# Adding semantic scores on TensorE as two float32r parts instead of three bfloat16 parts

### What is the reference?

```python
text_probs = softmax(einsum('bqc,bkc->bqk', q, k_text) * scale)
q_sem = einsum('bqk,bkc->bqc', text_probs, text)
sem = einsum('bqc,bnc->bqn', q_sem, ip) * scale
fused = scores + SEM_SCALE * sem[:, None, :, :]     # the same sem for all heads
ip_probs = softmax(fused) * spatial_mask            # layer 0 only
out = (text_out + ip_out) @ Wout + bout + residual
```

### What was edited?

The semantic scores are kept as two float32 numbers: the value with its low 12 bits cleared, and the rest. They are read by TensorE as float32r, with an identity in float32r, in two matmuls for each of the halves 1, 3 and 5. Only the upper 512 columns are split, as no matmul reads the lower ones; the float32 copy of all 1024 columns stays for the additions. The splitting needs ScalarE only for the float32 copy, VectorE for two operations, and GpSimd not at all. The parts are stored and loaded in one transfer each.

```diff
-    sem_k_dram = nc.dram_tensor("sem_k_dram", (B, P, PARTS, KC * S), BF16, kind="Internal").ap()
+    sem_k_dram = nc.dram_tensor("sem_k_dram", (B, P, 2, L), F32, kind="Internal").ap()
...
+        id_r = sb("id_r", [P, P], F32R)
...
-        sem_k_first = sb("sem_k", [P, PARTS, KC * S], BF16)
+        sem_k = [sb(f"sem_k{i}", [P, 2, L], F32R) for i in range(2)]
...
-        UNITS = ["k0", "krem", "q", "k1", "s0", "s1"]
+        UNITS = ["k0", "krem", "q", "k1"]
...
-                        sp.dma_start(sem_k_dram[b, :, :, h * L:(h + 1) * L], src).then_inc(done, 16)
...
+                sp.wait_ge(dve_prep.sem, dve_prep.at(b, dve_job["s1_low"]))
+                sp.dma_start(sem_k_dram[b], sem_k_out).then_inc(sem_k_stored.sem, 16)
+                sp.dma_start(sem_k32_dram[b], sem_k32_out).then_inc(sem_k32_stored.sem, 16)
...
-                    for p in range(PARTS):
-                        mm = pe.matmul(o[:, :], id_b[:, :], sem_k[slot][:, p, part * L:(part + 1) * L],
-                                       start=False, stop=(p == PARTS - 1), skip_group_check=True)
+                    for p in range(2):
+                        mm = pe.matmul(o[:, :], id_r[:, :], sem_k[slot][:, p, :],
+                                       start=False, stop=(p == 1), skip_group_check=True)
...
                     copy("s32", sem_k32_out[:, h * L:(h + 1) * L], bank_of(f"s{h}"))
-                    high_part(4 + h)
...
-                for u in range(4, 6):
-                    take_rest(u)
+
+                dve.wait_ge(act_prep.sem, act_prep.at(b, act_job["s1_32"]))
+                dve.wait_ge(sem_k_stored.sem, sem_k_stored.at(b, 0))
+                dve.tensor_single_scalar(sem_k_out[:, 0, :].bitcast(I32), bank_of("s1").bitcast(I32), HIGH,
+                                         ALU.bitwise_and).then_inc(dve_prep.sem, 1)
+                dve.wait_ge(dve_prep.sem, dve_prep.at(b, dve_job["s1_high"]))
+                dve.tensor_tensor(sem_k_out[:, 1, :], bank_of("s1"), sem_k_out[:, 0, :], ALU.subtract)\
+                    .then_inc(dve_prep.sem, 1)
```

More of the change, by code:

```diff
@@ L15 @@
 BF16 = mybir.dt.bfloat16
+F32R = mybir.dt.float32r
+I32 = mybir.dt.int32
 ACT = mybir.ActivationFunctionType
@@ L56 @@
 VW = 32
+HIGH = -4096
 IPC = 9
@@ L146, in build @@
         parts = [flat[:, u * half:(u + 1) * half].bitcast(BF16).rearrange("p (a b) -> p a b", a=PARTS)
-                 for u in range(6)]
-        rest = [flat[:, 6 * half + u * L:6 * half + (u + 1) * L] for u in range(6)]
+                 for u in range(len(UNITS))]
+        split_end = len(UNITS) * (half + L)
+        rest = [flat[:, len(UNITS) * half + u * L:len(UNITS) * half + (u + 1) * L] for u in range(len(UNITS))]
+        sem_k_out = flat[:, split_end:split_end + 2 * L].rearrange("p (a k) -> p a k", a=2)
         ctx_slot = [ctx_sb[:, :, :], sums[:, 0:2 * L // S, :].rearrange("p a b -> p (a b)").rearrange(
@@ L156, in build @@
         yT = x_sb
-        sem_k32_out = flat[:, 6 * (half + L):6 * (half + L) + KC * S]
+        sem_k32_out = flat[:, split_end + 2 * L:split_end + 2 * L + KC * S]
         sem_q_out = fused[:, :].bitcast(F32).rearrange("p (t k) -> p t k", t=QT)
@@ L163, in build @@
                  .rearrange("p (t k) -> p t k", t=QT)]
-        sem_k = [sem_k_first[:, :, :], wk_sb[:, :, :, :].rearrange("p a b c -> p (a b c)").bitcast(BF16)
-                 .rearrange("p (a b) -> p a b", a=PARTS)]
         sem_k32 = [sem_k32_first[:, :], wv_sb[:, :, :, :].rearrange("p a b c -> p (a b c)")[:, 0:KC * S]]
@@ L199, in build @@
         products = Signal(sem("products"), 16)
[L200 to L203, removed]
+        act_prep = Signal(sem("act_prep"), 18)
+        dve_prep = Signal(sem("dve_prep"), 17)
+        split_done = Signal(sem("split_done"), len(UNITS))
+        unit_stored = [Signal(sem(f"stored_{u}"), k, 16) for u, k in zip(UNITS, (3, 6, 6, 3))]
+        sem_k_stored = Signal(sem("sem_k_stored"), 1, 16)
         sem_q_stored = Signal(sem("sem_q_stored"), 1, 16)
         sem_k32_stored = Signal(sem("sem_k32_stored"), 1, 16)
-        prep_signals = [*ctx_in, *x_in, products, act_prep, dve_prep, split_done, sem_q_stored, sem_k32_stored, *unit_stored]
+        prep_signals = [*ctx_in, *x_in, products, act_prep, dve_prep, split_done, sem_q_stored, sem_k32_stored, sem_k_stored, *unit_stored]
         kq_in = [Signal(sem(f"kq_in{g}"), 2, 16) for g in range(NG)]
@@ L246, in build @@
         pool_signals = [*([s_pooled] if POOLED else []), split_done, m_split, v_placed, joined, res_biased, q1_split]
-        dma_signals = [*ctx_in, *x_in, *unit_stored, sem_q_stored, sem_k32_stored, *kq_in, m_row_in, sem_q_in, sem_k_in,
+        dma_signals = [*ctx_in, *x_in, *unit_stored, sem_q_stored, sem_k32_stored, sem_k_stored, *kq_in, m_row_in, sem_q_in, sem_k_in,
                        res_in, y_stored, q1_stored]
@@ L255, in build @@
             ["k0_32", "k0_hi", "krem_32", "krem_hi", "q_32", "q_hi", "gram", "v0", "e0", "e1",
-             "v1", "v2", "v3", "v4", "pT", "k1_hi", "s0_32", "s0_hi", "s1_32", "s1_hi"])}
+             "v1", "v2", "v3", "v4", "pT", "k1_hi", "s0_32", "s1_32"])}
         dve_job = {n: i + 1 for i, n in enumerate(
             ["k0_r", "k0_mid", "krem_r", "krem_mid", "q_r", "q_mid", "max", "nmax", "rsum",
-             "p0", "p1", "k1_r", "k1_mid", "semq0", "semq1", "s0_r", "s0_mid", "s1_r", "s1_mid"])}
+             "p0", "p1", "k1_r", "k1_mid", "semq0", "semq1", "s1_high", "s1_low"])}
         last_reader = {"gram": "gram", "txt": "e1", "pT": "pT", **{f"v{i}": f"v{i}" for i in range(5)},
-                       "semq0": "semq0", "semq1": "semq1", **{u: u + "_r" for u in UNITS}}
+                       "semq0": "semq0", "semq1": "semq1", "s0": "s0_32", "s1": "s1_low", **{u: u + "_r" for u in UNITS}}
         block = ctx.enter_context(nc.Block())
@@ L335, in store_batch @@
                 for u, name in enumerate(UNITS):
[L336 to L342, removed]
                     sp.wait_ge(split_done.sem, split_done.at(b, u + 1))
@@ L345, in store_batch @@
                     src = parts[u]
-                    if name in ("s0", "s1"):
-                        h = int(name[1])
-                        sp.dma_start(sem_k_dram[b, :, :, h * L:(h + 1) * L], src).then_inc(done, 16)
-                        if name == "s1":
-                            sp.dma_start(sem_k32_dram[b], sem_k32_out).then_inc(sem_k32_stored.sem, 16)
-                        continue
                     for r in range(PARTS):
@@ L365, in store_batch @@
                             sp.dma_start(dst.rearrange("j c k -> c j k"), src[0:CT, :, S:2 * S]).then_inc(done, 16)
+                if load_next:
+                    sp.wait_ge(products.sem, products.at(b, pe_job["k1"]))
+                    load_batch(b + 2, slot)
+                sp.wait_ge(dve_prep.sem, dve_prep.at(b, dve_job["semq1"]))
+                sp.dma_start(sem_q_dram[b], sem_q_out).then_inc(sem_q_stored.sem, 16)
+                sp.wait_ge(dve_prep.sem, dve_prep.at(b, dve_job["s1_low"]))
+                sp.dma_start(sem_k_dram[b], sem_k_out).then_inc(sem_k_stored.sem, 16)
+                sp.dma_start(sem_k32_dram[b], sem_k32_out).then_inc(sem_k32_stored.sem, 16)
             def load_kq(layer, b, g):
@@ L376, in load_sem_k @@
             def load_sem_k(b, slot):
-                sp.dma_start(sem_k[slot], sem_k_dram[b]).then_inc(sem_k_in.sem, 16)
+                sp.dma_start(sem_k[slot][:, :, :].bitcast(F32), sem_k_dram[b]).then_inc(sem_k_in.sem, 16)
                 sp.dma_start(sem_k32[slot], sem_k32_dram[b]).then_inc(sem_k_in.sem, 16)
@@ L395, in _ @@
                     store_batch(pair * 2 + 2, 0, True)
-            for s in (*unit_stored, sem_q_stored, sem_k32_stored):
+            for s in (*unit_stored, sem_q_stored, sem_k32_stored, sem_k_stored):
                 sp.wait_ge(s.sem, s.at(0, s.per))
@@ L541, in _ @@
             for s in (act_prep,):
-                pool.wait_ge(s.sem, s.at(B - 1, act_job["s1_hi"]))
+                pool.wait_ge(s.sem, s.at(B - 1, act_job["s1_32"]))
             pool.wait_ge(kinds_in, (1 + NG) * 16)
@@ L692, in _ @@
             pe.wait_ge(dve_prep.sem, dve_prep.at(B - 1, dve_job["k1_r"]))
-            pe.wait_ge(id_b_ready, 1)
+            pe.wait_ge(id_b_ready, 2)
             pe.wait_ge(zeroed, 2)
@@ L872, in _ @@
             act.activation(id_b[:, :], id_f[:, :], ACT.Copy).then_inc(id_b_ready, 1)
+            act.activation(id_r[:, :], id_f[:, :], ACT.Copy).then_inc(id_b_ready, 1)
             with act.Fori(0, B) as b:
@@ L962, in _ @@
             take_m_rows(0, 0)
-            for s in (*unit_stored, sem_k32_stored):
+            for s in (*unit_stored, sem_k32_stored, sem_k_stored):
                 act.wait_ge(s.sem, s.at(B - 1, s.per))
```

### Where does the old version spend its time?

One profiled execution on the slowest core, in us unless ns is written; L12 is line 12 of the kernel. 1 busy time (PEld: TensorE's weight loads), 2 busy tenths in 40 slices (PEclk: granted clock), 3 DMA queues, 4 the chain that ended last, 5 costly groups with the idle time before them and its releaser, 6 DMA issues.

```text
span 878.2 us, 22188 instructions
## 1 busy us (share of the span) xinstructions
PE 817.9 (93%) x6032; PEld 425.6 (48%) x6072; DVE 632.6 (72%) x1585; ACT 544.0 (62%) x1114; POOL 329.4 (38%) x805
## 2 busy tenths in 40 slices
PE   6999999769999997999899999999999999999996
PEld 4667666424454543545355454545434444344343
DVE  5556544468888876888688888877777777777770
ACT  2445433326776764666566767676777777777774
POOL 1333423324535453545535455443222222323221
PEclk9999998969999999999999999999999999999998
DMA  8999999954143423343332432242332332323210
GB/s 242 337 303 295 300 313 339 312 178 129 53 137 98 137 63 100 105 130 112 95 118 67 130 111 80 59 111 78 102 84 67 87 82 68 94 68 88 82 28 25
DMA packets 99577, 118.66 MB, mean 135 GB/s; under 512 B 8476, under 2 KB 80156, under 8 KB 99484
## 3 DMA queue, kind: packets, MB, share of 16 engines
q1 hardware_dynamic: 99508, 117.92, 44.6%
HBM read 61.89 MB, written 52.06 MB: 130 GB/s over the span
## 4 chain that ended last, share of the span: by engine, by line
PE 67%; issue 16%; DMA 6%; POOL 5%; SPq 2%; ACT 2%; DVE 1%; POOLq 0%; DVEq 0%; ACTq 0%
PE by_key L739 18%; PE pv_bank L757 18%; PE by_query L706 14%; PE by_key L744 8%; DMA qs<-mrow 6%; POOL probs L481 5%; PE misc L795 2%; PE pv_bank L767 2%; PE by_key L774 1%; ACT mrow L948 1%; PE misc L786 1%; PE misc L813 1%; PE misc L814 1%; SPq L359 1%; ACT probs L935 1%
## 5 line engine op out<-in xcount | busy, mean ns | idle before, releaser
L935 ACT ACTIVATE probs<-by_key 128x512 f32<-128x512 f32 x440 | 252.4, 591 | 43.0 <-PE by_key L739 31.5
L739 PE MATMUL by_key<-qs,ks 120*128 120x256 bf16 x1280 | 241.1, 276 | 30.4 <-DMA qs<-mrow 20.2
L706 PE MATMUL by_query<-ks,qs 96*128 96x512 bf16 x640 | 214.5, 387 | 5.0 <-DVE mx L1069 4.8
L757 PE MATMUL pv_bank<-probs,vtile 128*32 128x256 f32 x2560 | 197.1, 392 | 1.3 <-ACT probs L935 1.0
L739 PEld LDWEIGHTS by_key<-qs,ks 120*128 120x128 bf16 x1280 | 98.3, 98 | 201.4 <-ACT probs L935 49.6
L935 ACT ACTIVATE probs<-probs 128x512 f32<-128x512 f32 x200 | 116.8, 621 | 90.9 <-DVE probs L1098 90.9
L1072 DVE TENSOR_REDUCE mx<-by_query 128x2 f32<-128x870 f32 x160 | 168.7, 1055 | 0.0
L1061 DVE TENSOR_REDUCE mx<-by_query 128x2 f32<-128x154 f32 x320 | 100.7, 315 | 70.2 <-PE by_query L706 67.2
L524 POOL TENSOR_TENSOR weighed<-weighed,mask_sb 128x64 f32<-128x64 f32 x80 | 23.5, 294 | 318.4 <-DVE weighed L1082 318.4
L481 POOL TENSOR_TENSOR probs<-probs 128x512 bf16<-128x512 f32 x48 | 55.6, 1157 | 119.0 <-DVE probs L1031 119.0
L757 PEld LDWEIGHTS pv_bank<-probs,vtile 128*32 128x32 f32 x2560 | 55.1, 108 | 89.8 <-issue 75.4
(11 more groups left out here) (118 smaller groups left out, 1016.4 us busy)
## 6 DMA issues: line engine op xcount, KB each, us to landing
ks<-k_stack SPq DMA_DIRECT2D x80, 288.0 KB
k_stack<-probs SPq DMA_DIRECT2D x48, 384.0 KB, 4.5
qs<-q_stack SPq DMA_DIRECT2D x80, 144.0 KB
sem_k_dram<-probs SPq DMA_DIRECT2D x16, 384.0 KB, 4.2
k_stack<-probs SPq DMA_DIRECT2D x48, 96.0 KB, 3.6
q_stack<-probs SPq DMA_DIRECT2D x24, 192.0 KB, 2.2
q_stack<-q_parts SPq DMA_DIRECT2D x24, 192.0 KB, 2.8
sem_k_dram<-probs SPq DMA_DIRECT2D x8, 512.0 KB, 4.9
```

What stands on the lines that cost most here:

```text
L706: mm = pe.matmul(by_query_bank[j % 2][:, t, :], qs[0:MROW, g, j, t * P:(t + 1) * P], ks[0:MROW, g, j, :], start=True, stop=True)
L739: mm = pe.matmul(o[:, c * S:(c + 1) * S], ks[0:KROWS, g, j, k * P:(k + 1) * P], qs[0:KROWS, g, j, :], start=(not here or c == 0), stop=not ...
L757: mm = pe.matmul(pv_bank[VW * j:VW * (j + 1), 0:S], vtile[:, g, c, j, :], probs[:, (HG * g + j) % RING, c * S:(c + 1) * S], start=(c == 0) ...
L935: act.activation(place, src, ACT.Exp, scale=SCALE).then_inc(probs_ready.sem, 1)
```

### How fast was the old version?

| what | value |
|---|---|
| time, median of 3 runs | 883.0 us (882.7 to 883.93) |
| time of the profiled execution | 880.18 us |
| its span | 878.2 us |
| TensorE (PE) busy | 817.9 us, 93% |
| VectorE (DVE) busy | 632.6 us, 72% |
| ScalarE (ACT) busy | 544.0 us, 62% |
| GpSimd (POOL) busy | 329.4 us, 38% |
| moved by transfers | 118.66 MB |

### What was expected?

The prediction took layer 0 to be bound by TensorE (93.97 of 100 us busy) and the preparation to have transfers 93% busy beside a busy TensorE. Sum: 883 - 17 (layer 0) - 4 (preparation) = 862 us, range 853 to 879.

### Faster or slower?

Run time went down by 3.8%.

The kernel after the change takes 849.0 us (median of 4 runs, 848.43 to 849.34) and the kernel before 882.85 us: a ratio of 0.9618, 95% interval 0.9600 to 0.9636, or 34 us less. The profiled execution of the kernel before took 880.2 us, less than its median, and so the two traces differ by 30.6 us only. The forecast was 862 us, with a range from 853 to 879.

A forecast was written before the change was run, and what follows sets the result against it.

The forecast's parts named there:

- Both discounts: Layer 0: 70% of 24.5 us counted, 17 us; preparation: about half of 7 us counted, 4 us.
- the prediction's own 24.5 and 7 us: Full gains before discounting: 24.5 us off TensorE in layer 0, 7 us of transfers in the preparation if only transfers bound it.
- The price of a sweep, 24.5 us for 120: Layer 0, TensorE: a 512-column sweep costs about 0.2 us; one in three goes, 120 times, if float32r runs at bfloat16 rate.
- the float32r weight load would hide behind the matmuls: Layer 0, TensorE: a float32 weight load is already hidden behind matmuls of that length, so no cost was added.
- The strongest way to the other side: Layer 0: 4-byte columns cost twice as much, sweeps 0.8 us against 0.6, 24 us more; about 903 us, chance one in six.
- I count 70% of it: 17 us: Layer 0: waits for the row of maxima and VectorE's additions take back some of 24.5 us, leaving 17 us.
- I count about half: 4 us: Preparation: 256 KB less stored per batch gives 7 us if only transfers bound it; TensorE also busy, so 4 us.
- the halving: Preparation: the transfers' 7 us cut to about 4 us because TensorE shows 101 of 110 us busy.
- Operations put at nothing: Preparation: ScalarE, VectorE and GpSimd each lose two operations per batch; no row prices them, so no gain was added.

### Why was the prediction wrong?

The direction held, and so did the two sources of the gain, a sweep less in layer 0 and fewer bytes in the preparation. Both discounts on them were too large, and what binds the preparation was read wrongly: the measured 849.0 us lies 4 us under the range's lower end of 853. Undiscounted, the prediction's own 24.5 and 7 us would have given 851.5 us.

**The main cause of the 34 us** is TensorE's one identity sweep less in each of 120 halves of layer 0. With that alone, two bfloat16 sweeps instead of three and the preparation untouched, the kernel took 858.6 us beside 882.8: 24.2 us, with an interval of 20.6 to 26.7. The rest is the preparation: with a third float32r sweep put back, so that only the preparation's gain was left, it took 872.1 us, 10.7 us under the kernel before. The two sum to 34.9 us, beside 33.8 measured.

**The price of a sweep, 24.5 us for 120, was right.** It came from the difference of bfloat16 matmuls of 256 and 512 columns, 0.2 us. The third float32r sweep cost 0.19 us. That the float32r weight load would hide behind the matmuls nearly held: it lasts 188 ns instead of 96, and a half with two float32r sweeps cost about 0.03 us more than one with two bfloat16 ones.

**The strongest way to the other side did not come.** It had a 4-byte column cost twice as much, as float32 does in this kernel (256 columns 379 ns, in two records), and 903 us. The float32r sweep has one record, 388 ns at its shortest beside 377 for bfloat16. The float32 transposes, which have one record and 271 ns for 128 columns, said nothing of float32r.

**"I count 70% of it: 17 us" failed.** The prediction took VectorE's additions and the wait for the row of maxima as delays that a faster TensorE would run into, and took off 7 us for them. With one sweep less and nothing else changed, layer 0 shrank by 22.4 us in the trace, from 391.8 to 369.4. TensorE's waits in it grew by 3.0 us: for the row of maxima from 20.2 to 21.6 us, for VectorE's additions from 3.7 to 5.0 us, for ScalarE from 3.9 to 4.2 us. That is less than half of what was taken off, and none of it shows in the 24.2 us of the medians. In the kernel after, inside a turn of the loop an item gained 2.3 us of its 15 x 0.2 = 3.1; with two bfloat16 sweeps it gained 2.8, and the 0.5 us between them go to float32r. Across the two turns of the loop the kernel after gained 3.8 and 4.0 us. Of TensorE's two waits at the first of them, 2.05 us for ScalarE and 2.10 us for VectorE before, only the first, 2.09 us, is left after, and the waits for the row of maxima fell to 13.9 us. Neither came with one bfloat16 sweep less, where VectorE's wait was 2.5 us at both turns; why they come with the full change was not tested.

**"I count about half: 4 us" failed more.** It took TensorE, busy for 101 of the first 110 us, as a second limit beside the transfers with 93%, and split the difference. The preparation goes by its transfers. TensorE's batch took 18.59 us in both kernels, but the transfers' batch took 20.2 us before and 19.0 us after, so that before they fell behind by 1.6 us in each batch. From the first batch's last store to the last batch's they were 97 and 98% busy, and this stretch took 145.6 us before and 136.7 us after. The delay reached TensorE only in the last three batches, where the loads of layer 0 come on top: there TensorE stood idle behind ScalarE, which waited for the stores that still read the keys' buffer (11.8 us before, 5.9 us after). With the 256 KB a batch put back, stored by one more transfer and loaded in one more part, the kernel took 855.6 us instead of 849.0, and the waits were 11.5 us again. With 384 KB and one transfer a batch taken out of the kernel before instead, it gained 11.9 us. So 6.6 us, where the prediction had 7 before it halved them, are the bytes and the transfer that carries them; by the common rate of 314 to 318 GB/s the bytes are enough to explain them. So the step that failed is the halving: the bytes are paid in full.

**Operations put at nothing.** The prediction gave no price to the two operations a batch that ScalarE, VectorE and GpSimd each lose. A further 3.0 us lie between two kernels with the same bytes and as many sweeps, one with these operations and the old order of stores and one without. In their traces, 5.8 us apart, 3.2 us fall ahead of layer 0, which starts at 188.1 and 184.9 us. Whether the operations, the order and waits of the stores or the number type give them stays open.

**The clock was not in the sum either.** Behind the 3.4 us in which TensorE stood idle before, the granted clock was 0.55 and 0.60 in the next two stretches of 4 us, and four records of 320 columns took 2.42 us, beside 1.28 us in the kernel after, whose clock stayed at 1.00 there. The transfers were full through these stretches, so this need not have cost the kernel time; no run here tells.

### What carries over to other kernels?

When a stage has two resources near full, measure the beat of each from batch to batch. Here TensorE's was 18.59 us and the transfers' 20.2 us: the one with the longer beat set the stage's time, long before TensorE waited for it, and the delay came in the last batches. The shares of busy time, 92 and 93% over the first 110 us, did not tell them apart. A removed sweep was worth nearly its full price here on a TensorE that was 93% busy; the waits that were to take 30% of it back took little. So before discounting for a wait, ask whether it is one that a faster engine lengthens.

### What did the runs show of the hardware?

- A float32r sweep of 128 x 512 has one record and cost the kernel 0.19 us, a bfloat16 one 0.20 us (24.2 us by 120). A float32 matmul of 256 columns takes 379 ns a record, as long as a bfloat16 one of 512 (378 ns), and has two records. The float32r weight load lasts 187 to 191 ns beside 95 to 96 ns in bfloat16, and in a half the two float32r sweeps cost about 0.03 us more than two bfloat16 ones. The Trainium skill, "TensorE: Matmul & The Clock Gate", section "Weight-path perf modes", has the fast weight load on for 128 weights whenever the type is not FP32; the identity has 128 weights in both types here, and loaded at half the rate in float32r. The trace agrees with that rule if float32r counts as FP32 in it, which no run here shows.
- TensorE's granted clock fell from 1.00 to 0.55 and 0.60, about the lower of its levels, 1.2 GHz, behind an idle time of 3.4 us, and was at 1.00 again in the stretch from 140 us on. (The means of 4 us hold some time at either level.) The Trainium skill, "TensorE: Matmul & The Clock Gate", section "What's actually happening", describes a gate that halves the clock by how busy TensorE has been; by that rule the trace agrees.
- With the transfers 96 to 98% busy, four kernels with 42.2 to 45.8 MB in the stretch (worked out from its length and rate) moved 314 to 318 GB/s each, and the stretch took 134.1 to 145.6 us.
